# First layer's attention with its operands stacked by halves of the batch on partitions 0-63 and 64-127

### What is the reference?

```python
h = layernorm(x) * (1 + ca) + sa
q, k, v = h @ w_q.T, h @ w_k.T, h @ w_v.T            # 64 columns each
sq, sk = elu_plus_one(q), elu_plus_one(k)
mem  = (sq @ memory) / clip(sq @ memory_norm)
loc  = (sq @ cumsum(sk^T v)) / clip(sq . cumsum(sk)) # causal, per batch
g = sigmoid(gate)
x = x + ga * ((g * mem + (1 - g) * loc) @ w_o.T)
# then: h = layernorm(x)*(1+cb)+sb; x = x + gb * ffn(h)   (shared and routed parts)
# then the second layer: windowed attention, 16 experts
```

### Which lines change?

The batches are split into two halves h of two batches j. Sigma(q), sigma(k), state, output weights, memory and the turned result hold half h on partitions 64h to 64h+63. The 64-row products alternate halves, with half h in its own bank. The products of the masked scores all come before those of the state. Transposes of sigma(k) and of the result take two batches at once, and the state's update is two products of 130 columns for four of 65. Scores move from bank 3 to banks 0 and 1, so `h_b` waits for the mask of the chunk after. VectorE's sigma and mask are split by halves; three small loads are added.

```diff
-SMALL_LOADS = 13
+SMALL_LOADS = 16
-        wog, maug = t("wog", [DM, B, D]), t("maug", [DM, DM + 1])
+        wog, maug = t("wog", [P, 2, D]), t("maug", [P, DM + 1])
-        sq, sk = sg[0:DM], ex[0:DM]
+        sq, sk = t("a_sq", [P, 2 * P]), t("a_sk", [P, 2 * P])
-        state = t("a_state", [DM, B, DM + 1])
+        state = t("a_state", [P, 2, DM + 1])
-        cT = t("a_combT", [DM, TOK])
+        cT = t("a_combT", [P, 2 * P])
+        half = [slice(h * DM, (h + 1) * DM) for h in range(2)]
+        pair = [(0, 0), (1, 0), (0, 1), (1, 1)]
+        LOC, ST0 = 2 * A1, 4 * A1
...
             def comb_b(c):
-                act.copy(cT[:], X[0:DM, 2]).then_inc(ba, 1)
+                act.copy(cT[:], X[:, 2, 0:2 * P]).then_inc(ba, 1)
...
             def sigma(c):
                 v.wait_ge(aa, AA(c, "exp"))
-                v.tensor_tensor(sq, ex[0:DM], sg[0:DM], ALU.add).then_inc(av, 1)
-                v.wait_ge(av, AV(c, "sigq"))
-                v.tensor_tensor(sk, ex[DM:P], sg[DM:P], ALU.add).then_inc(av, 1)
+                reach(v, at, AT(c - 1, "state"))
+                for dst, part, name in ((sq, half[0], "sigq"), (sk, half[1], "sigk")):
+                    for h in range(2):
+                        cols = slice(h * 2 * P, (h + 1) * 2 * P)
+                        ins = v.tensor_tensor(dst[half[h]], ex[part, cols], sg[part, cols], ALU.add)
+                    ins.then_inc(av, 1)
             def scores(c):
-                v.tensor_tensor(amask, X[:, 3].rearrange("p (b q) -> p b q", b=B), causal.unsqueeze(1).to_broadcast([P, B, P]), ALU.mult).then_inc(av, 1)
+                for h in range(2):
+                    ins = v.tensor_tensor(amask[:, 2 * h:2 * h + 2], X[:, h, 0:2 * P].rearrange("p (j q) -> p j q", j=2),
+                                          causal.unsqueeze(1).to_broadcast([P, 2, P]), ALU.mult)
+                ins.then_inc(av, 1)
...
             def scores_a(c):
                 pe.wait_ge(av, AV(c, "sigk"))
-                for b in range(B):
-                    ins = pe.matmul(X[:, 3, bs[b]], sk[:, bs[b]], sq[:, bs[b]], start=True, stop=True)
+                reach(pe, bv, BV(c - 1, "x"))
+                for h, j in pair:
+                    ins = pe.matmul(X[:, h, bs[j]], sk[half[h], bs[j]], sq[half[h], bs[j]], start=True, stop=True)
                 ins.then_inc(at, 1)
                 pe.wait_ge(aa, AA(c, "v"))
-                for b in range(B):
-                    ins = pe.transpose(X[:, 2, B * DM + b * DM:B * DM + (b + 1) * DM], sk[:, bs[b]], ident[0:DM, 0:DM])
+                for j in range(2):
+                    ins = pe.transpose(X[:, 2, (2 + j) * P:(3 + j) * P], sk[:, bs[j]], ident[:])
             def values_a(c):
-                for b in range(B):
-                    ins = pe.matmul(X[:, 3, aug[b]], sq[:, bs[b]], maug[:], start=True, stop=True)
+                for h, j in pair:
+                    ins = pe.matmul(X[:, 2 + h, j * A1:(j + 1) * A1], sq[half[h], bs[j]], maug[half[h]], start=True, stop=True)
                 ins.then_inc(at, 1)
-                for b in range(B):
-                    pe.matmul(X[:, 2, aug[b]], amask[:, b, :], vaug[:, b, :], start=True, stop=False)
-                    ins = pe.matmul(X[:, 2, aug[b]], sq[:, bs[b]], state[:, b, :], start=False, stop=True)
+                local = lambda h, j: X[:, 2 + h, LOC + j * A1:LOC + (j + 1) * A1]
+                for h, j in pair:
+                    pe.matmul(local(h, j), amask[:, 2 * h + j, :], vaug[:, 2 * h + j, :], start=j == 0, stop=False)
+                for h, j in pair:
+                    ins = pe.matmul(local(h, j), sq[half[h], bs[j]], state[half[h], j, :], start=False, stop=j == 1)
                 ins.then_inc(at, 1)
-                for b in range(B):
-                    o = X[0:DM, 2, ST0 + b * A1:ST0 + (b + 1) * A1] if b < 3 else X[0:DM, 3, ST0:ST0 + A1]
-                    ins = pe.matmul(o, ktok[:, b, :], vaug[:, b, :], start=True, stop=True)
+                for j in range(2):
+                    ins = pe.matmul(X[:, 2 + j, ST0:ST0 + LOC], ktok[:, 2 * j:2 * j + 2, :].rearrange("p b d -> p (b d)"), vaug[:, j::2, :],
+                                    start=True, stop=True)
             def turn_b(c):
-                for b in range(B):
-                    ins = pe.transpose(X[0:DM, 2, bs[b]], comb[:, b, :], ident[:])
+                for j in range(2):
+                    ins = pe.transpose(X[:, 2, bs[j]], comb[:, 2 * j:2 * j + 2, :].rearrange("p b d -> p (b d)"), ident[:])
             def out_b(c):
-                for b in range(B):
-                    ins = pe.matmul(X2[:, b * D:(b + 1) * D], cT[:, bs[b]], wog[:, b, :], start=True, stop=True)
+                for h, j in pair:
+                    ins = pe.matmul(X[:, h, j * D:(j + 1) * D], cT[half[h], bs[j]], wog[half[h], j, :], start=True, stop=True)
             def h_b(c):
                 pe.wait_ge(bv, BV(c, "h"))
+                reach(pe, av, AV(min(c + 1, NC - 1), "masked"))
```

More of the change, by code:

```diff
@@ L309, in layer0 @@
         sign = sbrow
-        qk_raw, v_raw, o_raw = ex[:, 0:D], ex[0:DM, D:2 * D], sg[:, 0:2 * DM].rearrange("p (t m) -> p t m", t=T2)
+        qk_raw, v_raw, o_raw = ex[:, 0:D], ex[0:DM, D:2 * D], sg[:, 0:4 * DM].rearrange("p (t m) -> p t m", t=T2)
         woT = cT[:, 0:D]
@@ L314, in layer0 @@
         gcol, mn, gv = t("gcol", [P, 1]), am[:, 5 * P:5 * P + DM], t("gv", [P, 4])
-        garow = hB[0:DM]
+        garow = hB
         wm1 = tmp[:].rearrange("p b d -> p (b d)").rearrange("p (t n) -> p t n", t=T2)
@@ L385, in layer0 @@
         bs = [slice(b * P, (b + 1) * P) for b in range(B)]
-        aug = [slice(b * (DM + 1), (b + 1) * (DM + 1)) for b in range(B)]
         dm = [slice(b * DM, (b + 1) * DM) for b in range(B)]
         X2 = X[:, 0:2].rearrange("p a n -> p (a n)")
+        half = [slice(h * DM, (h + 1) * DM) for h in range(2)]
+        pair = [(0, 0), (1, 0), (0, 1), (1, 1)]
+        hj = lambda ap_: ap_.rearrange("p (h j d) -> p h j d", h=2, j=2)
         bd = lambda ap_: ap_.rearrange("p (b d) -> p b d", b=B)
         A1 = DM + 1
-        ST0 = B * A1
+        LOC, ST0 = 2 * A1, 4 * A1
         RANK = 400
@@ L578, in _ @@
                 (qk_raw[0:DM, :], a["L0_attn_w_q"]), (qk_raw[DM:P, :], a["L0_attn_w_k"]), (v_raw, a["L0_attn_w_v"]),
-                (o_raw, a["L0_attn_w_o"].rearrange("(t p) m -> p t m", p=P)),
-                (maug[:, 0:DM], a["L0_attn_memory"]),
-                (maug[:, DM:DM + 1], a["L0_attn_memory_norm"].rearrange("(p o) -> p o", o=1)),
+                (o_raw[:, :, 0:DM], a["L0_attn_w_o"].rearrange("(t p) m -> p t m", p=P)),
+                (o_raw[:, :, DM:P], a["L0_attn_w_o"].rearrange("(t p) m -> p t m", p=P)),
+                (maug[0:DM, 0:DM], a["L0_attn_memory"]),
+                (maug[DM:P, 0:DM], a["L0_attn_memory"]),
+                (maug[0:DM, DM:DM + 1], a["L0_attn_memory_norm"].rearrange("(p o) -> p o", o=1)),
+                (maug[DM:P, DM:DM + 1], a["L0_attn_memory_norm"].rearrange("(p o) -> p o", o=1)),
                 (mn, a["L0_attn_memory_norm"].partition_broadcast(P)),
@@ L592, in _ @@
             act.copy(wvT[:], X[:, 1, 0:2 * DM].rearrange("p (t n) -> p t n", t=T2)).then_inc(sa, 1)
-            act.copy(woT, X[0:DM, 2, 0:D]).then_inc(sa, 1)
+            act.copy(woT, X[:, 2, 0:D]).then_inc(sa, 1)
             act.wait_ge(small_in, 16 * SMALL_LOADS)
@@ L663, in _ @@
         def _(v):
-            mem = X[:, 3, 0:ST0].rearrange("p (b d) -> p b d", b=B)
-            loc = X[:, 2, 0:ST0].rearrange("p (b d) -> p b d", b=B)
+            mem = X[:, 2:4, 0:LOC].rearrange("p h (j d) -> p h j d", j=2)
+            loc = X[:, 2:4, LOC:ST0].rearrange("p h (j d) -> p h j d", j=2)
+            per_row = lambda i: rd[:, i, :].rearrange("p (h j) -> p h j", h=2)
             def stats_a(c):
@@ L703, in combine @@
                 v.wait_ge(sv, SV(0, "state"))
[L704 to L708, removed]
+                v.tensor_scalar(per_row(0), mem[:, :, :, DM], MEM_EPS, None, ALU.max)
+                v.tensor_scalar(per_row(1), loc[:, :, :, DM], MEM_EPS, None, ALU.max).then_inc(av, 1)
+                for h, name in ((0, "state"), (1, "stateb")):
+                    own = X[half[h], 2:4, ST0 + 0:ST0 + LOC][:, :, h * A1:(h + 1) * A1]
+                    v.tensor_tensor(state[half[h]], state[half[h]], own, ALU.add).then_inc(av, 1)
                 v.wait_ge(av, AV(c, "den"))
@@ L716, in combine @@
                     v.wait_ge(sp_, G(0, "causal"))
-                v.tensor_tensor(memn[:], mem[:, :, 0:DM], rd[:, 0, :].unsqueeze(2).to_broadcast([P, B, DM]), ALU.mult).then_inc(av, 1)
+                wide = lambda i: per_row(i).unsqueeze(3).to_broadcast([P, 2, 2, DM])
+                by_half = lambda ap_: ap_.rearrange("p (j h) d -> p h j d", h=2)
+                v.tensor_tensor(by_half(memn[:]), mem[:, :, :, 0:DM], wide(0), ALU.mult).then_inc(av, 1)
                 reach(v, bt, BT(c - 1, "combT"))
```

(18 more changed lines are left out.)

### Where does the old version spend its time?

The page is one execution under the profiler, slowest core; times in us unless marked ns, Lnnn a source line. Parts: engine busy times, 40 slices in busy tenths (PEclk is TensorE's granted clock), DMA queues, the critical chain, the costliest instruction groups (busy, mean ns, idle before and its releaser), DMA issues. The chain is left out here.

```text
span 1381.6 us, 21045 instructions
## 1 busy us (share of the span) xinstructions
PE 1197.1 (87%) x7224; PEld 1057.1 (77%) x7224; DVE 828.1 (60%) x1718; ACT 550.6 (40%) x1011; POOL 541.4 (39%) x396
## 2 busy tenths in 40 slices
PE   4889999999999999982777888755999799999995
PEld 3668888888888888871666776644887699999994
DVE  1455776655445555545677888865555566666662
ACT  3335566544221111212253434423443355555552
POOL 2222334222200000006664224220567378888886
PEclk9869999999999999995888899966999899999998
DMA  7001110101109971113111000005444667767662
GB/s 260 31 19 40 35 46 17 46 16 28 35 20 136 166 121 39 40 28 132 32 31 47 16 15 15 31 16 169 157 165 155 169 149 161 162 163 169 148 122 39
DMA packets 107260, 116.99 MB, mean 85 GB/s; under 512 B 12574, under 2 KB 98046, under 8 KB 107058
## 3 DMA queue, kind: packets, MB, share of 16 engines
q1 hardware_dynamic: 63954, 70.94, 17.0%
q0 software_dynamic: 21552, 33.91, 11.2%
q10 hardware_dynamic: 21680, 11.16, 6.2%
HBM read 69.29 MB, written 46.55 MB: 84 GB/s over the span
## 5 line engine op out<-in xcount | busy, mean ns | idle before, releaser
L2274 POOL DMA_INDIRECT out<-expert_out,ew_idx x80 | 139.7, 1746 | 34.4 <-issue 20.4
L1315 POOL DMA_INDIRECT gathered<-ffn_out,slots x32 | 35.9, 1122 | 237.7 <-POOLq L251 226.3
L243 PE MATMUL X<-expert_hin,ew_h 128*128 128x320 f32 (+1 forms) x384 | 120.7, 314 | 2.4 <-DVE expert_hin L1877 1.7
L244 PE MATMUL X<-expert_hin,ew_h 128*128 128x320 f32 (+1 forms) x384 | 119.8, 312 | 0.0
L245 PE MATMUL X<-expert_hin,ew_l 128*128 128x320 f32 (+1 forms) x384 | 119.7, 312 | 0.0
L2283 POOL DMA_INDIRECT ew_gains<-batch_gates,ew_batch x80 | 90.4, 1131 | 43.9 <-issue 22.9
L650 ACT ACTIVATE f_parts<-X 128x512 fp32r<-128x512 f32 x66 | 35.8, 595 | 179.3 <-PE X L1153 179.3
L799 DVE TENSOR_TENSOR f_parts<-f_hid,f_parts 128x512 fp32r<-128x512 f32 x64 | 58.0, 907 | 81.6 <-ACT f_parts L571 81.5
L1145 PE MATMUL Y<-rw,f_hS 128*128 (+1 forms) x396 | 100.5, 402 | 0.0
L1163 PE MATMUL X<-rw,f_parts 128*128 (+1 forms) x264 | 93.9, 394 | 1.5 <-DVE f_parts L908 1.5
L2025 POOL DMA_INDIRECT expert_rows<-x,slot x64 | 66.5, 1038 | 58.2 <-DVE x L2135 38.5
(11 more groups left out here) (394 smaller groups left out, 3527.5 us busy)
## 6 DMA issues: line engine op xcount, KB each, us to landing
expert_rows<-a_mem ACTq DMA_DIRECT2D x1, 10320.0 KB, 91.1
ew_rows<-expert_rows SPq DMA_DIRECT2D x16, 645.0 KB, 4.5
ew_raw<-in_L_ffn_w_gate SPq DMA_DIRECT2D x16, 352.0 KB
ew_raw<-in_L_ffn_w_up SPq DMA_DIRECT2D x16, 352.0 KB
a_xn<-ffn_rows SPq DMA_DIRECT2D x33, 128.0 KB, 2.2
ffn_out<-f_hid SPq DMA_DIRECT2D x33, 128.0 KB, 1.7
staging<-in_L_ffn_w SPq DMA_DIRECT2D x8, 512.0 KB, 3.6
x_residual<-c_x SPq DMA_DIRECT2D x8, 512.0 KB, 2.9
```

Of the source, the lines that this page charges most:

```text
L243: pe.matmul(out, wh, xh, start=start, stop=False)
L244: pe.matmul(out, wh, xl, start=False, stop=False)
L2274: pool.indirect_dma_start(dram["out"], bass.IndirectOffsetOnAxis(idx[:, un.q, j:j + 1], 0), sw.out[:, un.q, j, :], None, compute_op=ALU.ad ...
```

### What were the times without the change?

| what | value |
|---|---|
| median of 3 executions | 1385.71 us (1385.43 to 1389.81) |
| span of the profiled execution | 1381.6 us |
| TensorE matmul (PE) busy | 1197.1 us, 87% of the span |
| TensorE weight load (PEld) busy | 1057.1 us, 77% |
| VectorE (DVE) busy | 828.1 us, 60% |
| ScalarE (ACT) busy | 550.6 us, 40% |
| PE busy from 160 to 320 us | 157.1 of 160 us |
| VectorE busy from 160 to 320 us | 98.9 of 160 us |

### Faster or slower?

About level: a run takes 0.33% less time than it did.

| | before | after |
|---|---|---|
| median, 12 runs each | 1385.57 us | 1381.1 us |
| ratio, 95% interval | | 0.9967 (0.9951 to 0.9982) |
| span of the profiled execution | 1381.6 us | 1374.2 us |

A forecast was written before the change was run, and what follows sets the result against it. The prediction took TensorE's in-order queue to bound the first layer: 29 us saved, less 16 us of waits for the mask and 2 us for sigma's split and loads, gives 11 us, so 1375 us, range 1362 to 1390 us.

The forecast's parts named there:

- The gain on TensorE: First layer, TensorE's work between feed-forward steps: 3.7 us less a turn, 29 us in eight turns.
- forecast savings of 8, 4 and 3 us: Output, memory and scores products: halves side by side save 1.0, 0.5 and some 0.4 us a turn.
- The masked and state products: Grouped instead of alternating, their four pairs should fall from 2.9 to 1.6 us with the state's half overlapped.
- the fewer transposes and the wider state update: TensorE's state update and transposes: some 0.5 us more saved a turn.
- The wait for the mask: Transposes of h wait for the next chunk's mask: 2.3 us in seven turns, 16 us, all on TensorE's queue.
- The failed step: The split of sigma and three more loads: a cost of about 2 us.
- The rival that did not come: Halves do not overlap: about 11 us gained, waits take 16 to 20, ending near 1392 us; slower by over 0.3%: 0.20.

### Why was the prediction right in direction and more than twice too hopeful?

**The main cause.** The forecast was a gain of 11 us, and 4.5 us were measured. TensorE's work shrank by 31 us, but its waits in the first 400 us grew by 26 us (34.7 to 60.7 us): 13.6 us for the mask, which is new, 10.1 us more for sigma, 3.1 us more for the small loads at the start, less 0.8 us elsewhere. Between the output products and the transposes of the feed-forward input h, TensorE gave up its place as the bound of the turn to VectorE's in-order queue. The part of that queue from the addition to x to the mask took 16.6 us a turn, and 16.3 us in the like turn before; it did not shrink with TensorE's work. In the turn near 190 us the way from the output products to those transposes grew from 19.1 us (177.06 to 196.14) to 23.0 us (174.03 to 197.00), while the rest of the turn, up to the next output products (at 217.13 before, 216.09 us after), shrank from 21.0 to 19.1 us.

**The gain on TensorE (forecast 29 us): right in mechanism and in total.** Two 64-row products on different halves do lie over each other: output products 18.1 to 9.4 us, memory 9.7 to 5.8, scores 10.2 to 7.1, all near the forecast savings of 8, 4 and 3 us. Two terms missed and made up for each other. The masked and state products, no longer alternating, fell from 31.5 to 16.6 us, 15 us where 10 were forecast; the fewer transposes and the wider state update gave 1.4 us (15.9 to 14.5 us) where 4 were. The Trainium skill's page "TensorEngine Tiling (Array Packing)", section "Theoretical Speedup", states up to 2 times for a small dimension of at most 64; the trace agrees, with 1.9 for the output products. That the products alternate was not needed: with all of one half before the other the output products took the same, 9.6 us.

**The wait for the mask (forecast 16 us): right in kind and near in size.** It was 13.6 us in seven turns. The same wait put alone into the kernel before cost some 12 us, at the same granted clock of 0.96. Taken out of the changed kernel, by scores in other banks, it gave 22 us, more than its length: the granted clock from 100 to 320 us rose from 0.95 to 0.99 as well.

**The failed step: all other costs, the sigma step split in two on VectorE and three more small loads, were put at about 2 us.** TensorE's waits at these two places grew by 13.2 us. Its first wait, for the loads, went from 16.7 to 19.8 us (18.9 to 19.8 us in all traces with the three loads more). The wait for sigma went from 3.8 to 13.9 us, and the split itself is little of that: the pair of additions took 1.41 us before and 1.73 us after in the turn near 190 us, 0.3 us a turn. The rest, by estimate 7 to 8 us, is that TensorE came sooner to a point which VectorE reached no sooner. From the start of the output products to the scores it was 14.8 us before and 15.6 us after in that turn (177.06 to 191.88, 174.03 to 189.62 us), though TensorE's own work in it had shrunk. That the wait is for VectorE's queue is shown by moving sigma ahead in it: the wait fell from 13.9 to 3.5 us. The prediction took every us off TensorE as a us off the turn, unless TensorE waited at the one place that the diff shows, and left out the waits on an engine that was as late as before. No run took back the split or the loads alone.

With sizes as measured the sum is 31 - 13.6 - 13.2 = 4 us, and 4.5 us were measured. That they come so close is partly luck: the spans of the two profiled executions, from which these sizes are read, differ by 7.4 us, the changed kernel's being the fastest of its twelve.

**The two waits hang together.** With sigma earlier in VectorE's queue the changed kernel's wait for sigma fell by 10.4 us, the mask's grew by 16.5 us, and the kernel was 4 us slower. With the mask's wait gone as well, the same edit gave 7 us. So the wait for the mask held TensorE to the end of VectorE's queue, and an earlier sigma could only move the waiting there. How much GpSimd's hold on VectorE adds to that queue (4.27 us for an operation of 0.69 us, 3.83 us before the change) stays open: moving GpSimd's operation moved the hold with it.

**The rival that did not come.** That the halves do not overlap and the kernel ends at 1392 us: the output products' 18.1 us before and 9.4 us after show that they do.

### What carries over to other kernels?

When work is taken off the busiest engine, follow the next engine's queue through the same turn and ask at which points the first will now arrive early; each is a wait to be priced, also where the diff adds none. Look at where a result is put as closely as at how fast it is made: here the choice of banks 0 and 1 for the scores tied two chunks together, and scores in banks 3 and 2 made the same idea worth 24 us against the kernel before, and not 4.5 us. Moving a wait to another place is not removing it: with sigma earlier the changed kernel lost 4 us, and once the mask's wait was gone the same edit gained 7 us, so test the two places together.

### What did the runs show of the hardware?

64-row products on different halves of the partitions overlapped to the same time whether the program alternated the halves or gave first all of one half and then all of the other (9.4 and 9.6 us busy for the output products, 18.1 us with all of them on one half).

A VectorE operation was held until a GpSimd operation beside it ended: 2.37 us for one that takes 0.16 us elsewhere, beside a GpSimd operation of 2.39 us that ended with it. The Trainium skill's page "SBUF — State Buffer", section "Who interferes with whom", states that a VectorE instruction with two inputs in SBUF contends with a GpSimd instruction that reads SBUF, as its second input comes through the read interface that both share; the trace agrees, at 2.37 us.

Taking a wait of 13.6 us out of a kernel with many other pauses gave 22 us (granted clock 0.95 with it, 0.99 without, from 100 to 320 us). Putting a like wait of 14.7 us into the kernel before cost some 12 us, at an unchanged clock of 0.96.
